# The output projection of an attention kernel, for two token pairs at once with stationary weights

## The chip, the core and the metric

The kernel runs on one core of a Trainium2 chip. TensorE multiplies matrices, VectorE (DVE in the rows), ScalarE (ACT) and GpSimd (POOL) do elementwise work, SyncE (SP) issues transfers. Each engine takes its instructions in program order; they meet through semaphores. The metric is the device time of one execution in microseconds (µs), less is better.

## The reference

128 sequences of 64 tokens with 128 features go through one cross-attention (16 heads of 64, causal) and a mixture of 8 experts of which each token takes two:

```
x1 = x + softmax(q k^T / 8, causal) v @ Wo + bo     # q from layernorm(x), k and v from ctx
xn = layernorm(x1)
z  = layernorm(xn) * ln_g + ln_b
w  = top-2 of softmax(z @ rW + rb), normalised to 1
out = x1 + xn + sum over e of w[e] * (gelu(z @ W1[e] + b1[e]) @ W2[e] + b2[e])
```

`Wo` has 1024 rows and 128 columns. What matters here is that the routing of a token needs its finished attention row.

## The kernel before

The work is written out by hand, engine by engine, with semaphores between them; there is no planner. Two sequences make a *pair* (128 tokens, one per partition), four pairs a *group* (16 groups, 64 pairs). Attention runs over the groups, the experts follow as 71 tiles of 256 rows. In attention each engine has a function `group(g)` with a loop over the pairs i = 0 to 3 of the group; the names T, V, K, O, P, RZ, RL, RX are units of work that pass through a ring of five PSUM banks (`ring`), which ScalarE or VectorE empties. The order of `ORDER` is the same on all engines.

For pair n, at its turn i, TensorE does in this order: for even i the transposes of new inputs (`P`), half of the values (`V{i}0`), the scores, **the projection of pair n - 2** (`project`, line 1007), then key units `K{i}0` to `K{i}3` for later pairs with the transposes of the probabilities of pair n - 1 (`t_half`, line 975) between them, the other half of the values, and the product of probabilities and values of pair n - 1 (`attend`, line 992). At i = 2 it also turns the routing rows `zrow` of the group before (`r_transposes`, line 929) and multiplies them by the router (line 945), at i = 3 it counts ranks (lines 957 to 965). The third pass of the second value half waits until ScalarE has copied the transposed probabilities (line 746).

The projection has eight matmuls in fp32 (sixteen records in the trace, two for each), which sum over the 1024 rows of `Wo`. The heads' output `oT` is the stationary side, `Wo` moves, so that the result stands with tokens on partitions, as `xs` does:

```
for j in range(H // 2):
    last = pe.matmul(o_ps[:, 0:D], oT[:, j, :], wo_s[:, j, :], start=(j == 0), stop=(j == H // 2 - 1))
last.then_inc(att_ps, 1)
```

VectorE takes, for pair n: at i = 0 the input statistics and masks of the next group; for even i the low part of new inputs (`in_l`, line 1244), without which the key unit `K{i}0` of TensorE does not start; the row maximum and shift of both halves of the scores (lines 1256, 1258); `add_attention(n - 2)` (line 1249), which adds the projection to `xs`; at i = 1 the statistics of the finished rows of the group before (`norm_stats`, `twice_normed`, lines 1186 to 1197); at i = 3 `route_c` (from line 1338), which reads the ranks out of PSUM; then `normalize_half` twice (lines 1264 to 1268) after ScalarE's exponential. At i = 2 and 3 there are also routing steps (`route_b`, `route_a`).

GpSimd waits for the statistics of i = 1 (line 545), centres and scales those rows into `zrow` (line 554) and scatters rows of earlier groups to memory in between (line 605). ScalarE empties the ring, takes the exponentials (line 765) and lays the mask into the score banks.

Of the kernel before, what the change touches and what calls it, by code (L numbers as in the profile page):

```python
# [35 lines left out]
P = 128  # L36
# [70 lines left out]
def xattn_ffn_kernel(nc, x, ctx_in, mask, Wq, Wk, Wv, Wo, bo, ln_g, ln_b, rW, rb, W1, b1, W2, b2, out):  # L107
# [30 lines left out]
    with ExitStack() as es:  # L138
# [19 lines left out]
        oT = sb("oT", [P, H // 2, P])  # L158
# [125 lines left out]
        o_ps = bank[7]  # L284
        vec_at, rb_at, b1_at = (bank[7][:, at:at + n] for at, n in ((0, E * FC + 2), (32, E), (64, E * FC)))
# [22 lines left out]
        att_ps = sem("att_ps")  # L308
        att_ok = sem("att_ok")
# [390 lines left out]
        def _(act):  # L700
# [55 lines left out]
            def heads_unit(gr, name):  # L756

                act.wait_ge(unit, gr.done(name))
                b = int(name[2])
                act.activation(oT[:, :, S * b:S * b + S], ring[gr.bank(name)].rearrange("p (j q) -> p j q", q=S),  # L760
                               ACT.Copy).then_inc(act_ev, 1)

# [10 lines left out]
            def group(g, first=False, last=False):  # L773
                gr, r = group_of(g, first, last), g - 1
                for i in range(GP):
# [7 lines left out]
                    if keyed:  # L783
                        key_unit(gr, f"K{i}0")
                    exp_half(n, par, 1)
# [103 lines left out]
        def _(pe):  # L889
# [106 lines left out]

            def project(n, taken):

                pe.wait_ge(act_ev, taken)
                if isinstance(n, int) and n == 0:  # L1000
                    pe.wait_ge(ld_w[3], 16)
                    pe.wait_ge(fold_ok, 1)
                    pe.wait_ge(w1_ok, 3)
                else:
                    pe.wait_ge(att_ok, n)
                for j in range(H // 2):
                    last = pe.matmul(o_ps[:, 0:D], oT[:, j, :], wo_s[:, j, :], start=(j == 0), stop=(j == H // 2 - 1))  # L1007
                last.then_inc(att_ps, 1)
# [50 lines left out]
            def group(g, first=False, last=False):  # L1059
                gr, r = group_of(g, first, last), g - 1  # L1060
                kept = start if first else group_of(0, True) if isinstance(g, int) and g == 1 else group_of(g - 1)
                for i in range(GP):
# [10 lines left out]
                    if not (first and i < 2):  # L1073
                        project(n - 2, gr.done(f"O{i - 1}1", 0) if i else kept.done("O31", 0))
# [4 lines left out]
                    if not (first and i == 0):  # L1079
                        t_half(gr, f"T{i}0", n - 1, 1 - par, 0)  # L1080
                    if keyed:
# [100 lines left out]
        def _(dve):  # L1182
# [64 lines left out]
            def add_attention(n):  # L1247
                dve.wait_ge(att_ps, n + 1)
                dve.tensor_tensor(xs[:, n, :], o_ps[:, 0:D], xs[:, n, :], ALU.add).then_inc(att_ok, 1)

# [187 lines left out]
            def group(g, first=False, last=False):  # L1438
# [3 lines left out]
                for i in range(GP):  # L1442
# [20 lines left out]
                    if not (first and i < 2):  # L1463
                        if i == 2:
                            dve.wait_ge(bo_ok, g + 1)
                        add_attention(n - 2)
                    if i == 1 and not first:
                        dve.wait_ge(att_ok, GP * g)
# [210 lines left out]
```

## Time and profile before

| | |
|---|---|
| runs | 923.42, 926.0, 928.19 µs, median 926.0 |
| profiled execution | 929.36 µs, its span 927.6 µs |
| busy in the span | TensorE 848.8, VectorE 739.0, ScalarE 607.4, GpSimd 506.3 µs |
| TensorE in the projection (line 1007) | 1024 records, 134.6 µs busy |
| attention | to about 693 µs; one group takes 41.2 µs (309.80, 350.98, 392.16) |
| mean granted clock of TensorE | 0.973 of 2.4 GHz |

The span runs from the first to the last instruction; the execution's own time is 1.8 µs longer. Busy time of TensorE counts overlapping instructions once, and ends of matmuls are modelled, so that the distance from one start to the next says more than a duration. In a timeline, a bracket at the end of a row gives the idle time of the engine ahead of it, and what released it.

### The profile page before, as it was taken

What the parts mean: (1) busy time and instruction counts of PE and PEld (TensorE: products, weight loads), DVE (VectorE), ACT (ScalarE), POOL (GpSimd) and SP (SyncE); (2) the same over time, 40 slices, a digit from 0 to 9 for tenths busy, and PEclk for the clock granted to TensorE, in tenths of its full rate; (3) what the DMA queues carried; (4) which work ended last, traced back from release to release, by engine and by line L of the source; (5) the groups of instructions that cost most, each with busy time, mean ns of one, the idle gap of its engine ahead of it and who ended that gap; (6) DMA issues with size and microseconds to landing.
All of it is one profiled execution on the core that took longest, in us unless ns stands there. A gap on an engine that the chain in (4) does not pass through costs nothing.

```text
span 927.6 us, 36120 instructions
## 1 busy us (share of the span) xinstructions
PE 848.8 (92%) x13368; PEld 744.7 (80%) x13368; DVE 739.0 (80%) x2238; ACT 607.4 (65%) x1317; POOL 506.3 (55%) x601
## 2 busy tenths in 40 slices
PE   8999899999999999999999999999868878888870
PEld 5888798888988898898889888898767767776650
DVE  5897689898988989898888989897948876566874
ACT  5677667776777677767766777677626535455763
POOL 3732545464645536464644546463435777777771
PEclk9899999999999999999999999999979999999995
DMA  9100101011010101011010101000012443335866
GB/s 290 53 25 3 40 12 41 6 40 32 20 34 11 40 6 40 9 42 31 14 37 9 40 6 40 26 14 15 11 47 67 128 107 102 95 102 170 232 194 215
DMA packets 55669, 56.71 MB, mean 61 GB/s; under 512 B 7335, under 2 KB 48593, under 8 KB 55601
## 3 DMA queue, kind: packets, MB, share of 16 engines
q1 hardware_dynamic: 46651, 37.94, 14.5%
q0 software_dynamic: 8640, 17.84, 5.6%
q8 instruction: 35, 0.57, 0.2%
q14 instruction: 33, 0.27, 0.1%
q10 hardware_dynamic: 310, 0.08, 0.1%
HBM read 32.62 MB, written 23.23 MB: 60 GB/s over the span
## 4 chain that ended last, share of the span: by engine, by line
PE 58%; DVE 13%; issue 10%; ACT 7%; POOL 5%; DMA 3%; DVEq 1%; SPq 1%; ACTq 0%; POOLq 0%
PE bank L1007 11%; PE bank L892 8%; PE bank L896 8%; PE bank L893 8%; PE bank L1023 6%; PE bank L992 6%; POOL mixed L694 5%; PE bank L975 5%; ACT kf L718 2%; ACT pT L746 2%; PE bank L945 2%; DMA mixed<-kf,ix_i 1%; DVE mx L1256 1%; DVE pr L1258 1%; PE bank L920 1%
## 5 line engine op out<-in xcount | busy, mean ns | idle before, releaser
L892 PE MATMUL bank<-in_h,Ah 128*128 128x256 f32 x654 | 207.8, 318 | 17.5 <-DVE Al L1546 17.3
L765 ACT ACTIVATE pr<-pr 128x512 f32<-128x512 f32 x128 | 80.8, 631 | 190.0 <-DVE pr L1258 190.0
L694 POOL DMA_INDIRECT mixed<-kf,ix_i x142 | 143.6, 1011 | 45.3 <-issue 38.3
L718 ACT ACTIVATE kf<-bank 128x512 f32<-128x512 f32 x256 | 157.2, 614 | 1.7 <-PE bank L896 0.6
L892 PEld LDWEIGHTS bank<-in_h,Ah 128*128 128x128 f32 x654 | 124.7, 191 | 25.8 <-DVE Al L1546 22.6
L896 PE MATMUL bank<-in_h,Al 128*128 128x256 f32 x512 | 144.6, 282 | 0.0
L893 PE MATMUL bank<-in_l,Ah 128*128 128x256 f32 x512 | 144.4, 282 | 0.0
L605 POOL DMA_INDIRECT slots<-zrow,slot_ix x120 | 122.4, 1020 | 31.3 <-issue 23.6
L540 POOL TENSOR_TENSOR idle_p<-half 128x1 f32<-128x1 f32 x114 | 39.5, 347 | 179.6 <-DVE slot_ix L1349 156.7
L1007 PE MATMUL bank<-wo_s,oT 128*128 128x128 f32 x1024 | 134.6, 286 | 2.5 <-ACT oT L760 2.5
L1268 DVE TENSOR_TENSOR pr<-pr,ri 128x512 f32<-128x512 f32 x128 | 126.6, 989 | 4.4
L1007 PEld LDWEIGHTS bank<-wo_s,oT 128*128 128x128 f32 x1024 | 122.2, 196 | 7.0 <-ACT oT L760 2.8
L545 POOL TENSOR_TENSOR rs<-ve,half 128x4 f32<-128x4 f32 (+1 forms) x32 | 43.5, 1361 | 111.6 <-DVE ve L1197 81.7
L1256 DVE TENSOR_REDUCE mx<-bank 128x8 f32<-128x512 f32 x128 | 87.3, 682 | 21.2 <-PE bank L1023 21.0
L893 PEld LDWEIGHTS bank<-in_l,Ah 128*128 128x128 f32 x512 | 97.9, 191 | 0.0
L896 PEld LDWEIGHTS bank<-in_h,Al 128*128 128x128 f32 x512 | 97.2, 190 | 0.0
L1150 PE MATMUL bank<-kf,pr 128*128 128x128 f32 x568 | 83.0, 290 | 12.8 <-ACT pr L843 12.8
L1258 DVE TENSOR_TENSOR pr<-bank,mx 128x512 f32<-128x512 f32 x128 | 88.5, 691 | 4.4
L1150 PEld LDWEIGHTS bank<-kf,pr 128*128 128x128 f32 x568 | 69.5, 193 | 23.8 <-ACT pr L843 19.1
L1023 PEld LDWEIGHTS bank<-kf 64*64 64x64 f32 x4096 | 67.2, 136 | 24.0 <-issue 24.0
L1264 DVE TENSOR_REDUCE sm<-pr 128x8 f32<-128x512 f32 x128 | 86.5, 675 | 0.0
L992 PEld LDWEIGHTS bank<-pT,vf 64*64 64x64 f32 x4096 | 66.3, 136 | 19.6 <-issue 18.5
(190 smaller groups left out, 1920.8 us busy)
## 6 DMA issues: line engine op xcount, KB each, us to landing
kf<-slots SPq DMA_DIRECT2D x71, 130.0 KB, 2.2
kf<-mixed SPq DMA_DIRECT2D x12, 512.0 KB, 5.7
xs<-in_x_dram SPq DMA_DIRECT2D x16, 256.0 KB, 3.3
c_in<-in_ctx_dram SPq DMA_DIRECT2D x16, 256.0 KB, 3.0
out_dram<-xs SPq DMA_DIRECT2D x16, 256.0 KB
mixed<-kf,ix_i POOLq DMA_INDIRECT x142
vf<-mixed SPq DMA_DIRECT2D x4, 512.0 KB, 4.9
slots<-zrow,slot_ix POOLq DMA_INDIRECT x120
```

The costliest lines, as they stand in the source:

```text
L605: pool.indirect_dma_start(out=slots, out_offset=bass.IndirectOffsetOnAxis(ap=ix[:, k, t:t + 1], axis=0), in_=rows[:, t, :], in_offset=None ...
L694: pool.indirect_dma_start(out=mixed, out_offset=bass.IndirectOffsetOnAxis(ap=ix_i[buf][:, j:j + 1], axis=0), in_=y_sb[buf][:, j, :], in_of ...
L718: act.activation(kfs[par][:, 2 * u:2 * u + 2, :], ring[gr.bank(name)].rearrange("p (h t) -> p h t", h=2), ACT.Copy).then_inc(act_ev, 1)
L892: pe.matmul(ps, lh, rh, start=True, stop=False)
L893: pe.matmul(ps, lh, rl, start=False, stop=False)
L896: return pe.matmul(ps, ll, rh, start=False, stop=True)
L992: last = pe.matmul(into[b][place, S * j:S * j + S], vf[par][seq, 2 * j + h2, :], pT[seq, j, 64 * (h2 ^ b):64 * (h2 ^ b) + 64], start=True, ...
L1007: last = pe.matmul(o_ps[:, 0:D], oT[:, j, :], wo_s[:, j, :], start=(j == 0), stop=(j == H // 2 - 1))
L1023: last = pe.matmul(s_ps[b][place, S * j:S * j + S], kfs[par][dims, j, toks], kfs[par][dims, H // 2 + j, toks], start=False, stop=True, ski ...
L1150: last = pe.matmul(into[:, j, :], hid[deep][:, c, j * P:(j + 1) * P], w_f[deep][:, c * D:(c + 1) * D], start=False, stop=(c == FC - 1), sk ...
L1258: dve.tensor_tensor(by_seq(par, t), src, mx[:, par, hs].unsqueeze(2).to_broadcast([P, 8, S]), ALU.subtract).then_inc(shifted, 1)
L1268: dve.tensor_tensor(by_seq(par, t), by_seq(par, t), ri[:, par, hs].unsqueeze(2).to_broadcast([P, 8, S]), ALU.mult).then_inc(probs, 1)
```

## The change

Two pairs are projected together at odd i (pairs n - 3 and n - 2); nothing is projected at even i. `Wo` is now stationary and `oT`, widened to two pairs, moves with 256 columns. The result has features on partitions, so ScalarE copies it to the new tile `oD` (`turned_copy`), and two transposes of TensorE (`project_back`) turn it, after the first transposes of the probabilities. VectorE adds 256 columns at once (`add_two`), after both normalising halves, and the statistics at i = 1 stand behind it. In odd pairs ScalarE takes the second exponential, then the copy, ahead of the first key unit. The last two pairs keep the old projection.

```
-        oT = sb("oT", [P, H // 2, P])
+        oT = sb("oT", [P, H // 2, 2 * P])
+        oD = sb("oD", [P, 2 * P])
...
+        turned_ps, rows_ps = bank[7][:, 0:2 * P], bank[7][:, 2 * P:4 * P]
...
-                act.activation(oT[:, :, S * b:S * b + S], ring[gr.bank(name)].rearrange("p (j q) -> p j q", q=S),
+                at = P * (1 - int(name[1]) % 2) + S * b
+                act.activation(oT[:, :, at:at + S], ring[gr.bank(name)].rearrange("p (j q) -> p j q", q=S),
                                ACT.Copy).then_inc(act_ev, 1)
+
+            def turned_copy(m):
+
+                act.wait_ge(prj_ps, m)
+                act.activation(oD[:, :], turned_ps, ACT.Copy).then_inc(prj_ok, 1)
...
-                    if keyed:
-                        key_unit(gr, f"K{i}0")
-                    exp_half(n, par, 1)
+                    if i % 2 == 1 and not (first and i == 1):
+                        exp_half(n, par, 1)
+                        turned_copy(2 * g + i // 2)
+                        if keyed:
+                            key_unit(gr, f"K{i}0")
+                    else:
+                        if keyed:
+                            key_unit(gr, f"K{i}0")
+                        exp_half(n, par, 1)
...
+            def project_two(taken, first=False):
 
                 pe.wait_ge(act_ev, taken)
...
+                for j in range(H // 2):
+                    last = pe.matmul(turned_ps, wo_s[:, j, :], oT[:, j, :], start=(j == 0), stop=(j == H // 2 - 1))
+                last.then_inc(prj_ps, 1)
+
+            def project_back(n, m, first=False):
+
+                pe.wait_ge(prj_ok, m)
+                if not first:
                     pe.wait_ge(att_ok, n)
+                for t in range(2):
+                    last = pe.transpose(rows_ps[:, t * P:(t + 1) * P], oD[:, t * P:(t + 1) * P], ident[:, :])
+                last.then_inc(att_ps, 2)
...
-                    if not (first and i < 2):
-                        project(n - 2, gr.done(f"O{i - 1}1", 0) if i else kept.done("O31", 0))
+                    projects = i % 2 == 1 and not (first and i == 1)
+                    if projects:
+                        project_two(gr.done(f"O{i - 1}1", 0), first=first)
...
                         t_half(gr, f"T{i}0", n - 1, 1 - par, 0)
+                    if projects:
+                        project_back(n - 3, 2 * g + i // 2, first=first)
...
+            def add_two(n):
+                dve.wait_ge(att_ps, n + 2)
+                two = xs[:, bass.ds(n, 2), :]
+                dve.tensor_tensor(two, rows_ps.rearrange("p (t d) -> p t d", d=D), two, ALU.add).then_inc(att_ok, 2)
...
-                    if not (first and i < 2):
-                        if i == 2:
-                            dve.wait_ge(bo_ok, g + 1)
-                        add_attention(n - 2)
-                    if i == 1 and not first:
-                        dve.wait_ge(att_ok, GP * g)
-                        norm_stats(lambda t: xs[:, r * GP + t, :], norm[1], s1_ok, r)
-                        twice_normed(r)
                     if i == 3 and not first:
                         dve.wait_ge(unit, gr.done("RX"))
                         route_c(r, ring[gr.bank("RX")], dve_ev)
                     normalize_half(n, par, 0)
                     normalize_half(n, par, 1)
+                    if i % 2 == 1 and not (first and i == 1):
+                        if i == 3:
+                            dve.wait_ge(bo_ok, g + 1)
+                        add_two(n - 3)
+                    if i == 1 and not first:
+                        dve.wait_ge(att_ok, GP * g)
+                        norm_stats(lambda t: xs[:, r * GP + t, :], norm[1], s1_ok, r)
+                        twice_normed(r)
```

The first place is VectorE in pair 1 of a group (group 1, which is written out without a loop). Before, from the last shift of the scores (`pr<-bank,mx`) on: the addition, the statistics (`st`, `mv`, `ve`), then normalising (`sm`, `ri`, `pr<-pr,ri`).

```order
L1258 TENSOR_TENSOR pr<-bank,mx 128x8x64
L1249 TENSOR_TENSOR xs<-bank,xs 128x128
L1186 BN_STATS st<-xs 128x6 x4
L1189 MEMSET idle 128x1
L1191 BN_AGGR mv<-st 128x2 x4
L1193 TENSOR_SCALAR ve<-mv 128x4
L1197 TENSOR_SCALAR ve<-mv 128x4
L1264 TENSOR_REDUCE sm<-pr 128x8
L1266 RECIPROCAL ri<-sm 128x8
L1268 TENSOR_TENSOR pr<-pr,ri 128x8x64
```

After the change, from the row behind the same shift on (line numbers of the changed kernel are higher):

```order
L1302 TENSOR_REDUCE sm<-pr 128x8
L1304 RECIPROCAL ri<-sm 128x8
L1306 TENSOR_TENSOR pr<-pr,ri 128x8x64
L1302 TENSOR_REDUCE sm<-pr 128x8
L1304 RECIPROCAL ri<-sm 128x8
L1306 TENSOR_TENSOR pr<-pr,ri 128x8x64
L1287 TENSOR_TENSOR xs<-bank,xs 128x256
L1219 BN_STATS st<-xs 128x6 x4
L1222 MEMSET idle 128x1
L1224 BN_AGGR mv<-st 128x2 x4
L1226 TENSOR_SCALAR ve<-mv 128x4
L1230 TENSOR_SCALAR ve<-mv 128x4
```

The addition and the five rows of statistics, which stood ahead of the six rows of normalising, stand behind them, and the addition has 256 columns.

The second place is TensorE in pair 3 of the same group, from the projection to the counting of ranks (`chosen_b`); between them stand the key units (`in_h,Ah` and the like) and the transposes of the probabilities (`ident,pr`). Before:

```order
L1007 MATMUL bank<-wo_s,oT 128x128 x8
L892 MATMUL bank<-in_h,Ah 128x256
L893 MATMUL bank<-in_l,Ah 128x256
L896 MATMUL bank<-in_h,Al 128x256
L892 MATMUL bank<-in_h,Ah 128x256
L893 MATMUL bank<-in_l,Ah 128x256
L896 MATMUL bank<-in_h,Al 128x256
L975 MATMUL bank<-ident,pr 128x128 x4
L892 MATMUL bank<-in_h,Ah 128x256
```

After:

```order
L1020 MATMUL bank<-oT,wo_s 128x256 x8
L907 MATMUL bank<-in_h,Ah 128x256
L908 MATMUL bank<-in_l,Ah 128x256
L911 MATMUL bank<-in_h,Al 128x256
L907 MATMUL bank<-in_h,Ah 128x256
L908 MATMUL bank<-in_l,Ah 128x256
L911 MATMUL bank<-in_h,Al 128x256
L990 MATMUL bank<-ident,pr 128x128 x4
L1029 MATMUL bank<-ident,oD 128x128 x2
L907 MATMUL bank<-in_h,Ah 128x256
```

The eight matmuls have become twice as wide with the sides exchanged, and two transposes of `oD` have come in behind those of the probabilities; the ranks follow behind both.

The third place is VectorE at the end of pair 3, from the ranks (`rt<-bank,next_slot`) to the end of the pair, after which the statistics of the next group's inputs follow. Before, with the addition ahead of the ranks:

```order
L1249 TENSOR_TENSOR xs<-bank,xs 128x128
L1338 TENSOR_TENSOR rt<-bank,next_slot 128x32
L1340 TENSOR_TENSOR next_slot<-bank,next_slot 128x8
L1343 TENSOR_TENSOR rt<-rt 128x32 x2
L1347 TENSOR_REDUCE rq<-rt 128x4 x2
L1349 CAST slot_ix<-rq 128x8
L1264 TENSOR_REDUCE sm<-pr 128x8
L1266 RECIPROCAL ri<-sm 128x8
L1268 TENSOR_TENSOR pr<-pr,ri 128x8x64
L1264 TENSOR_REDUCE sm<-pr 128x8
L1266 RECIPROCAL ri<-sm 128x8
L1268 TENSOR_TENSOR pr<-pr,ri 128x8x64
```

After:

```order
L1376 TENSOR_TENSOR rt<-bank,next_slot 128x32
L1378 TENSOR_TENSOR next_slot<-bank,next_slot 128x8
L1381 TENSOR_TENSOR rt<-rt 128x32 x2
L1385 TENSOR_REDUCE rq<-rt 128x4 x2
L1387 CAST slot_ix<-rq 128x8
L1302 TENSOR_REDUCE sm<-pr 128x8
L1304 RECIPROCAL ri<-sm 128x8
L1306 TENSOR_TENSOR pr<-pr,ri 128x8x64
L1302 TENSOR_REDUCE sm<-pr 128x8
L1304 RECIPROCAL ri<-sm 128x8
L1306 TENSOR_TENSOR pr<-pr,ri 128x8x64
L1287 TENSOR_TENSOR xs<-bank,xs 128x256
```

The ranks stand ahead of normalising as before; the addition has moved from ahead of the ranks to the end of the pair.

## Rows read from the trace of the kernel before

**Rows 1.** The page, engines: busy µs, share of the span, instructions.
```profile
PE 848.8 (92%) x13368; PEld 744.7 (80%) x13368; DVE 739.0 (80%) x2238; ACT 607.4 (65%) x1317; POOL 506.3 (55%) x601
```

**Rows 2.** Window, one group: length; PE, PEld, DVE, ACT, POOL busy; clock; DMA; GB/s.
```profile
350.98:392.16 41.18, 41.03 (x756) 36.66 (x757) 35.89 (x100) 29.76 (x62) 21.90 (x26) 1.00 0.08 25
```

**Rows 3.** Timeline of TensorE, pairs 2, 3 and 0: start, µs, operation, tile, count.
```profile
331.73 2.05 PE L1007 MATMUL bank<-wo_s,oT 128*128 128x128 f32 x16
333.54 0.36 PE L892 MATMUL bank<-in_h,Ah 128*128 128x256 f32 x1
...
334.69 0.37 PE L892 MATMUL bank<-in_h,Ah 128*128 128x256 f32 x1
...
335.48 0.60 PE L975 MATMUL bank<-ident,pr 128*128 128x128 f32 x4
335.91 0.60 PE L929 MATMUL bank<-ident,zrow 128*128 128x128 f32 x4
...
339.86 1.06 PE L945 MATMUL bank<-rW_g,z2T 128*128 128x8 f32 x8
340.78 0.48 PE L892 MATMUL bank<-Vh,in_h 128*128 128x512 f32 x1
...
342.74 2.05 PE L1007 MATMUL bank<-wo_s,oT 128*128 128x128 f32 x16
...
355.16 0.36 PE L892 MATMUL bank<-in_h,Ah 128*128 128x256 f32 x1
...
359.22 0.40 PE L893 MATMUL bank<-Vl,in_h 128*128 128x512 f32 x1
359.50 0.47 PE L896 MATMUL bank<-Vh,in_l 128*128 128x512 f32 x1
```

**Rows 4.** Groups by line: copies and additions of 256 columns out of PSUM.
```profile
L1546 DVE TENSOR_TENSOR Al<-bank,in_h 128x256 fp32r<-128x256 f32 x71 | 30.0, 423 | 7.1 <-ACT in_h L836 6.3
...
L836 ACT ACTIVATE in_h<-bank 128x256 fp32r<-128x256 f32 x71 | 27.4, 387 | 19.2 <-PE bank L1127 19.1
```

**Rows 5.** Timeline of VectorE, pair 1.
```profile
366.05 0.28 DVE L1249 TENSOR_TENSOR xs<-bank,xs 128x128 f32 x1
...
367.89 0.16 DVE L1197 TENSOR_SCALAR ve<-mv 128x4 f32<-128x4 f32 x1
367.96 0.68 DVE L1264 TENSOR_REDUCE sm<-pr 128x8 f32<-128x512 f32 x1
...
369.52 0.68 DVE L1264 TENSOR_REDUCE sm<-pr 128x8 f32<-128x512 f32 x1
```

**Rows 6.** Timeline of GpSimd, end of pair 1 and pair 2.
```profile
327.02 1.67 POOL L545 TENSOR_TENSOR rs<-ve,half 128x8 f32<-128x8 f32 x1 [4.58 <-DVE ve L1197]
...
334.59 1.03 POOL L554 TENSOR_TENSOR zrow<-xp,rs 128x512 f32<-128x512 f32 x1 [1.49 <-DMA slots<-zrow,slot_ix]
```

**Rows 7.** Timeline of VectorE, pair 3 into pair 0.
```profile
345.99 0.69 DVE L1258 TENSOR_TENSOR pr<-bank,mx 128x512 f32<-128x512 f32 x1
...
347.31 0.19 DVE L1338 TENSOR_TENSOR rt<-bank,next_slot 128x32 f32<-128x32 f32 x1 [0.43 <-PE bank L965]
...
354.24 0.68 DVE L1256 TENSOR_REDUCE mx<-bank 128x8 f32<-128x512 f32 x1
```

**Rows 8.** Timeline of ScalarE, pair 0.
```profile
355.68 0.63 ACT L765 ACTIVATE pr<-pr 128x512 f32<-128x512 f32 x1 [2.63 <-DVE pr L1258]
356.22 0.58 ACT L753 ACTIVATE vf<-bank 128x512 f32<-128x512 f32 x1
...
358.64 0.62 ACT L746 ACTIVATE pT<-bank 128x512 f32<-128x512 f32 x1
```

**Rows 9.** Windows around two idles of TensorE, columns as in rows 2.
```profile
99.90:102.60 2.70, 0.00 (x0) 0.00 (x0) 2.39 (x13) 1.70 (x5) 1.86 (x3) 0.93 0.12 42
102.70:105.60 2.90, 2.90 (x30) 2.15 (x34) 1.15 (x3) 0.60 (x1) 1.54 (x3) 0.50 0.08 18
...
742.60:744.60 2.00, 0.00 (x0) 0.00 (x0) 1.50 (x6) 0.00 (x0) 1.70 (x2) 1.00 0.71 149
```

More of the change, by code:

```diff
@@ L308, in xattn_ffn_kernel @@
         att_ps = sem("att_ps")
+        prj_ps, prj_ok = sem("prj_ps"), sem("prj_ok")
         att_ok = sem("att_ok")
@@ L995, in attend @@
                                 last.then_inc(unit, 1)
-            def project(n, taken):
+            def project_two(taken, first=False):
                 pe.wait_ge(act_ev, taken)
-                if isinstance(n, int) and n == 0:
+                if first:
                     pe.wait_ge(ld_w[3], 16)
@@ L1003, in project @@
                     pe.wait_ge(w1_ok, 3)
-                else:
-                    pe.wait_ge(att_ok, n)
+                for j in range(H // 2):
[4 more added lines that the diff above has]
+                if not first:
+                    pe.wait_ge(att_ok, n)
+                for t in range(2):
+                    last = pe.transpose(rows_ps[:, t * P:(t + 1) * P], oD[:, t * P:(t + 1) * P], ident[:, :])
+                last.then_inc(att_ps, 2)
+            def project(n, taken):
+                pe.wait_ge(act_ev, taken)
+                pe.wait_ge(att_ok, n)
                 for j in range(H // 2):
-                    last = pe.matmul(o_ps[:, 0:D], oT[:, j, :], wo_s[:, j, :], start=(j == 0), stop=(j == H // 2 - 1))
+                    last = pe.matmul(o_ps[:, 0:D], oT[:, j, P * (n % 2):P * (n % 2) + P], wo_s[:, j, :], start=(j == 0), stop=(j == H // 2 - 1))
                 last.then_inc(att_ps, 1)
```

## The prediction

> **What bounds the kernel now.** I read the table of engines first: TensorE is busy 848.8 of 927.6 µs [rows 1]. Then the windows, one per group of four pairs: in the group from 350.98 to 392.16 µs TensorE is busy 41.03 of 41.18 µs, VectorE 35.89, ScalarE 29.76 [rows 2]. So in attention TensorE is the bound, with 0.15 µs of air per group, and any wait it gets is paid in full. Then the timelines of the four engines over one period (pair 2 begins at 329.30, pair 3 at 340.78, pair 0 at 350.98, pair 1 at 360.99). What the reader is to look for there is not TensorE's own work, which hardly changes, but by how much TensorE arrives *after* the data it needs, at two places:
>
> - The transposes of the routing rows in pair 2 (L929) start at 335.91; the rows they turn (zrow) are finished by GpSimd at 334.59 + 1.03 = 335.62 [rows 3, 6]. The reserve is 0.29 µs less the way of the semaphore. That way is at most 0.29; I take 0.15, so the reserve is about 0.14 µs.
> - The key unit of pair 0 (355.16) needs the low part of the new inputs, which VectorE finishes just ahead of its row maximum at 354.24 [rows 3, 7]: a reserve of about 0.9 µs.
>
> **The change on TensorE.** Removed per two pairs: two projections of 331.73 to 333.54 = 1.81 µs each, 3.62 [rows 3]. Added: 16 records (two for each of the eight matmuls) whose moving side is 256 columns instead of 128, and two 128x128 transposes. No fp32 record of 256 columns is in the trace. Upper bound: a 512-column record took 0.28 µs to its successor (359.22 to 359.50, a small wait in it), 16 × 0.28 = 4.5 µs. Lower bound: eight records with only eight moving columns took 339.86 to 340.78, 0.115 each, as much as the 128-column records at 0.113; if that is a floor for loading weights and 256 columns still fit in it, 16 × 0.115 = 1.84 µs [rows 3]. I take the same price per column as now, 16 × 0.226 = 3.62 µs, since the known wide records lie nearer to it. The transposes: four of the same shape took 335.48 to 335.91, so 0.11 each, 0.22 [rows 3]. TensorE: 3.62 + 0.22 − 3.62 = +0.22 µs per two pairs.
>
> The Trainium skill, page "TensorE: Matmul & The Clock Gate", section "Part 4: PE-mode transpose", gives about 275 ns for a 128x128 transpose in a kernel; the rows have one starting every 0.11 µs, so 275 is a duration and not the rate. By the page's figure the two would cost 0.55 instead of 0.22, an estimate of +0.33 in each odd pair, some 4 µs over the kernel where it lies on the path.
>
> More important is where the work goes. Odd pairs now hold both projections (+1.81 + 0.22 ≈ +2.0 µs), even pairs none (−1.81).
>
> **ScalarE.** One copy of 128x256 out of PSUM per two pairs, 0.39 µs [rows 4]; ScalarE has 11 µs of air per group [rows 2], but the copy stands behind the second exponential, and TensorE's transposes wait for it (below).
>
> **First place: the statistics move behind the softmax (pair 1).** Now the addition follows the shifts at 366.05, and the variances that GpSimd waits for are out with the operation at 367.89. After the change both normalising halves come first (367.96 to 369.52, 1.56 each, 3.12 µs) [rows 5], and the addition is twice as wide: 0.42 as the 128x256 subtraction out of PSUM against 0.28 [rows 4, 5], +0.15. The exponential has come by then (pair 1's own start is unchanged). So the variances are 3.27 µs late. GpSimd sits idle for them (4.58 µs before 327.02, released by VectorE), and from there to the finished zrow is 335.62 − 327.02 = 8.6 µs of its own work and of its scatters [rows 6], nothing of which the change touches. TensorE comes to L929 only 2.0 − 1.81 = 0.2 µs later than now. So L929 starts 3.27 − 0.14 = **3.1 µs later**, 2.9 of it idle. Bounds: the second multiplication varies with what GpSimd does beside it; 2.8 to 3.6.
>
> **Second place: ranks, normalising, addition, next inputs (pair 3 into pair 0).** VectorE takes the ranks (L1338) ahead of normalising, and waits for TensorE's L965 there already now (0.43 µs at 347.31) [rows 7]. In the changed order TensorE comes to L965 later: the projection +1.81, the transposes +0.22, and a wait for the copied sum. That wait: shift done at 345.99 + 0.69 = 346.68 [rows 7], exponential 0.54 to the next issue (355.68 to 356.22) [rows 8], copy 0.39, 0.15 for the semaphore: 347.8. TensorE is through its key unit and first transposes at 342.74 + 3.62 + 1.15 (333.54 to 334.69) [rows 3] = 347.5, so it waits 0.3. Sum +2.3. Behind the ranks VectorE then has the two halves and, new, the wide addition (0.35 to the next start), before the statistics, masks and low part of the next group: the maximum of 354.24 moves by 2.3 + 0.35 = 2.65 µs relative to pair 3's start. Everything in pair 0 follows from it: exponential 355.68, transposed probabilities copied at 358.64, TensorE's third value pass, which needs them, 359.50 [rows 3, 8]. That TensorE has 1.81 µs less to do in pair 0 does not help: it waits about 1.4 µs at the key unit and 0.8 at the third pass. So pair 1 starts **2.6 µs later**. Bounds: with 4.5 µs of projection 3.3; with 1.84 still 2.6, since the copy behind the exponential comes at 347.8 either way. What a 256-column record costs therefore hardly enters the result.
>
> **The clock.** The one idle of TensorE of this size in attention, before 102.67, was followed by 2.9 µs at half clock (0.50, 1.2 of 2.4 GHz), which cost 1.45 µs; an idle of 2.05 µs at 742.6 left the clock at 1.00 [rows 9]. The new idle of 2.9 µs lies at or above the first. Neither bound is excluded (never, or in each group); I take half of the groups.
>
> **Sum.** The first place recurs in groups 2 to 14, 13 × 3.1 = 40; group 15, which has no keys in its later pairs and waits elsewhere, gets about 2; group 1 has no earlier rows to scatter, its zrow comes early. The second place: 13 × 2.6 = 34 (from group 1 into 2 TensorE stands idle now, which absorbs it). The odd pairs of the first groups and the tail: 1. Clock: 6.5 × 1.45 = 9. Together 86 µs. The profiled execution took 929.4 µs (span 927.6), 3.4 above the median of 926.0; 926 + 86 = **1012 µs**. FFN is not touched and moves back as a whole.
>
> **Rivals.**
> 1. *Only one place comes* (a reserve that I missed, as a GpSimd step that now overlaps): 926 + 35 to 40 = 961 to 966 µs. Against it: both waits stand in the rows with their releasers and repeat from group to group.
> 2. *TensorE's work decides, the waits stay hidden.* At my price 31 × 0.22 = +7, 933 µs. Against it: the reserves would have to be over 2.6 and 3.3 µs; they are 0.9 and 0.14.
> 3. *Faster: weights are the price of a record.* The 0.115 of eight columns against 0.113 of 128 speaks for a floor of that kind. Then a wide record costs no more, each two pairs save 3.62 − 1.84 − 0.22 = 1.56 µs, and 31 × 1.56 = 48: 878 µs. It decides only if zrow's reserve in pair 2 is over 3.3 µs, which the 0.29 of the rows contradicts; with the waits as they stand a cheaper record gains nothing. The same follows from the Trainium skill, page "TensorE: Matmul & The Clock Gate", section "LDWEIGHTS (loading the stationary operand)": a load's time goes by the stationary's columns, here 128 either way. The equal spacing agrees with that, and whether 256 fp32 columns still hide beneath it no row shows.
> 4. *The clock falls in every group*: 9 more, 1021; *never*: 1003. Both are inside the forecast.
>
> **How the numbers follow.** Forecast with both waits 0.82, one wait 0.08, rival 2 0.04, rival 3 0.03, and 0.03 for something above 1045. The range takes in the forecast with its bounds (13 × (2.8 + 2.6) = 70 without the clock, 996; 13 × (3.6 + 3.3) + 19 = 109, 1035) and most of the one-wait case: 964 to 1040. About 0.5% is what a measurement of this kernel can tell from no change. Faster 0.03; within 0.5% 0.03; slower 0.94.
>
> **What would show it.** In the profile after: TensorE idle of 2 to 3 µs before the transposes of zrow, released by GpSimd, with VectorE's second variance operation behind the normalising; VectorE idle of some 2 µs before the ranks in pair 3; TensorE waiting for VectorE's low part at the first key unit of pair 0; a group of about 47 µs instead of 41.2; ScalarE's copy of the sum directly behind the second exponential; stretches at 0.50 in attention if the clock term is right. The wide records would show 0.226 apart. It is wrong if the group stays near 41 to 42 µs, which would mean that zrow does not follow the variances by a fixed 8.6 µs.

## The result and the profile after

The changed kernel takes 1016.3 us (median of 10 runs, 1013.0 to 1019.7); the kernel before 925.9 (10 runs, 921.9 to 928.6). The ratio is 1.098, 95% interval 1.096 to 1.100. The profiled execution of the changed kernel took 1017.1 us, span 1015.3; against the 929.4 of before that is 87.7 more.

First the page after: its table of engines (against [rows 1]), and the line of engines of its chain that ended last (the work followed back from the last instruction, at each step to what released it).

```profile
PE 879.2 (87%) x12934; PEld 755.0 (74%) x12934; DVE 725.4 (71%) x2207; ACT 635.4 (63%) x1348; POOL 502.6 (49%) x601
...
DVE 26%; PE 20%; issue 17%; POOL 11%; DMA 5%; ACT 4%; DVEq 2%; POOLq 0%; ACTq 0%; SPq 0%
```

TensorE's busy share falls from 92% to 87% of a longer span: it waits. In the chain of before it held 58% and VectorE 13%; now VectorE holds 26% and TensorE 20%. So the end is no longer set by one engine, but by work handed to and fro. Two of the added waits, from the view of waits (engine, line, what was waited for; us in total, times, longest):

```profile
PE bank L944 <- POOL zrow L557: 35.0, 13, 2.7
...
PE bank L907 <- DVE in_l L1277: 21.5, 14, 2.6
```

The second count holds some waits outside this place too. Now one group, from pair 1 to the next pair 1, and one TensorE idle in pair 2 with the 2.8 us behind it (columns as in rows 2):

```profile
390.58:438.40 47.82, 42.82 (x728) 37.22 (x729) 34.74 (x98) 31.63 (x63) 21.59 (x26) 0.96 0.08 22
417.50:420.20 2.70, 0.05 (x1) 0.00 (x0) 2.56 (x7) 2.48 (x6) 1.31 (x1) 0.91 0.07 25
420.29:423.10 2.81, 2.81 (x14) 2.81 (x15) 0.51 (x1) 1.50 (x3) 2.73 (x3) 0.50 0.00 0
423.20:426.20 3.00, 3.00 (x79) 2.53 (x77) 0.00 (x0) 2.43 (x6) 0.01 (x1) 1.00 0.00 0
```

The first line answers to [rows 2]: 47.82 us instead of 41.18, TensorE busy 42.82. The other three are before, in and behind the half clock: TensorE does nothing for 2.7 us, then works at 0.50, then at 1.00. In each of groups 2 to 14 such an idle (2.25 us in group 2, 2.72 to 2.74 in the others) is followed by a stretch at 0.50.

How the group grew is best seen in where pairs 1 and 3 begin, by TensorE's first projection record in them (us, medians over groups 2 to 14 of the profiled run of each kernel, worked out from the trace; the last column is the sum of the two before it; the experiments stand here too, for the sections below):

| kernel | pair 1 to 3 | pair 3 to 1 | group |
|---|---|---|---|
| before | 20.92 | 20.27 | 41.19 |
| after | 25.36 (mean 25.27) | 22.69 | 48.05 |
| e1, before with late statistics | 23.79 | 20.29 | 44.08 |
| e2, after, ranks late | 25.38; 23.89 where the clock stays | 21.82 | 47.20 |
| e3, after, statistics earlier | 22.95 | 22.68 | 45.63 |
| e4, after, idle filled | 23.89 | 22.70 | 46.59 |
| e5, after, old form for two pairs | 25.29 | 22.31 | 47.60 |
| e6, after, e2 and e3 together | 23.01 | 21.81 | 44.82 |
| e7, after, half the projection | 25.12 | 22.69 | 47.81 |
| e8, before, new form pair by pair | 21.63 | 21.09 | 42.72 |
| e9, e6 with the old form | 22.02 | 21.22 | 43.24 |
| e10, e9, statistics in the old place | 22.10 | 21.23 | 43.33 |

TensorE's timeline after, pairs 1, 2, 3 and 0 (answers to [rows 3]):

```profile
403.07 3.72 PE L1020 MATMUL bank<-oT,wo_s 128*128 128x256 f32 x16
...
407.78 0.38 PE L1029 MATMUL bank<-ident,oD 128*128 128x128 f32 x2
407.92 0.36 PE L907 MATMUL bank<-in_h,Ah 128*128 128x256 f32 x1
...
420.29 1.09 PE L944 MATMUL bank<-ident,zrow 128*128 128x128 f32 x4 [2.73 <-POOL zrow L557]
...
433.16 0.44 PE L1029 MATMUL bank<-ident,oD 128*128 128x128 f32 x2
...
442.39 0.38 PE L907 MATMUL bank<-in_h,Ah 128*128 128x256 f32 x1 [1.54 <-DVE in_l L1277]
...
446.61 0.40 PE L908 MATMUL bank<-Vl,in_h 128*128 128x512 f32 x1
447.43 0.47 PE L911 MATMUL bank<-Vh,in_l 128*128 128x512 f32 x1 [0.42 <-ACT pT L749]
```

Pair 1's projection in the kernel before, to compare:

```profile
321.79 2.05 PE L1007 MATMUL bank<-wo_s,oT 128*128 128x128 f32 x16
```

Read it from pair 1's start at 403.07. The transposes of zrow (L944) come at 420.29, 17.22 later; before, L929 came 14.12 after pair 1's start (335.91 less 321.79, where its first projection record stands). So that place is 3.10 later, and TensorE is idle for 2.73 ahead of it, put down to GpSimd's zrow. The 16 wide records go from 403.07 to 406.44, 0.216 apart (median). The two transposes (L1029) are 0.14 ahead of the next start. At 442.39 the key unit of pair 0 waits 1.54 for VectorE's low part, and the third value pass behind it 0.42 for ScalarE's copy of the transposed probabilities. Behind the waits for zrow and for the low part stand VectorE and GpSimd (GpSimd answers to [rows 6], VectorE to [rows 5, 7]):

```profile
408.96 0.42 DVE L1287 TENSOR_TENSOR xs<-bank,xs 128x256 f32 x1
...
410.95 0.16 DVE L1230 TENSOR_SCALAR ve<-mv 128x4 f32<-128x4 f32 x1
...
434.97 0.19 DVE L1376 TENSOR_TENSOR rt<-bank,next_slot 128x32 f32<-128x32 f32 x1 [2.80 <-PE bank L980]
...
441.57 0.68 DVE L1277 TENSOR_TENSOR in_l<-bank,in_h 128x512 fp32r<-128x512 f32 x1
```

```profile
411.26 1.69 POOL L548 TENSOR_TENSOR rs<-ve,half 128x8 f32<-128x8 f32 x1 [8.23 <-DVE ve L1230]
...
418.83 1.31 POOL L557 TENSOR_TENSOR zrow<-xp,rs 128x512 f32<-128x512 f32 x1 [1.46 <-DMA slots<-zrow,slot_ix]
```

The addition (L1287) now starts at 408.96, after both normalising halves; the variances are out with the operation at 410.95, 8.04 after pair 1's start at its end, where it was 5.04 before (367.89 + 0.16 [rows 5], less 363.01, where the projection of that pair starts); GpSimd, idle for 8.23 us where it was 4.58, starts at 411.26 and has zrow at 418.83 + 1.31 = 420.14. In pair 3 VectorE stands 2.80 for the ranks of TensorE (0.43 before), and everything behind it is late by that. ScalarE's copy of the sum (answers to [rows 4, 8]):

```profile
432.20 0.63 ACT L774 ACTIVATE pr<-pr 128x512 f32<-128x512 f32 x1 [0.21 <-DVE pr L1296]
432.74 0.36 ACT L770 ACTIVATE oD<-bank 128x256 f32<-128x256 f32 x1
```

It stands directly behind the second exponential and ends at 433.10; TensorE's transposes start at 433.16, after a wait of some 0.24 us.

### The profile page after: what moved, and what is told of

It is laid out like the page before. It is cut to its first block, busy times and chain, and to the rows that moved or that the text cites. A ratio compares the mean times of both kernels' runs of the same rounds, so it can differ in the third digit from the quotient of the medians.

```text
span 1015.3 us, 35223 instructions
## 1 busy us (share of the span) xinstructions
PE 879.2 (87%) x12934; PEld 755.0 (74%) x12934; DVE 725.4 (71%) x2207; ACT 635.4 (63%) x1348; POOL 502.6 (49%) x601
## 4 chain that ended last, share of the span: by engine, by line
DVE 26%; PE 20%; issue 17%; POOL 11%; DMA 5%; ACT 4%; DVEq 2%; POOLq 0%; ACTq 0%; SPq 0%
POOL mixed L697 5%; DVE mx L1294 4%; DVE sm L1302 3%; PE bank L1007 3%; PE bank L911 3%; PE bank L907 3%; DMA slots<-zrow,slot_ix 3%; PE bank L908 3%; DVE pr L1296 2%; POOL rs L548 2%; PE bank L1053 2%; DMA mixed<-kf,ix_i 2%; POOL zrow L557 2%; DVE st L1219 2%; PE bank L960 2%
## 5 line engine op out<-in xcount | busy, mean ns | idle before, releaser
L907 PE MATMUL bank<-in_h,Ah 128*128 128x256 f32 x654 | 218.3, 334 | 41.0 <-DVE in_l L1277 21.5
L907 PEld LDWEIGHTS bank<-in_h,Ah 128*128 128x128 f32 x654 | 132.0, 202 | 53.0 <-issue 26.1
L908 PE MATMUL bank<-in_l,Ah 128*128 128x256 f32 x512 | 151.1, 295 | 0.0
L911 PE MATMUL bank<-in_h,Al 128*128 128x256 f32 x512 | 150.8, 295 | 0.0
L543 POOL TENSOR_TENSOR idle_p<-half 128x1 f32<-128x1 f32 x114 | 32.5, 285 | 217.3 <-DVE slot_ix L1387 200.3
L1020 PE MATMUL bank<-oT,wo_s 128*128 128x256 f32 x496 | 116.5, 388 | 0.0
L1306 DVE TENSOR_TENSOR pr<-pr,ri 128x512 f32<-128x512 f32 x128 | 112.3, 878 | 4.4
L908 PEld LDWEIGHTS bank<-in_l,Ah 128*128 128x128 f32 x512 | 104.6, 204 | 0.8
L911 PEld LDWEIGHTS bank<-in_h,Al 128*128 128x128 f32 x512 | 104.2, 204 | 0.0
L1020 PEld LDWEIGHTS bank<-oT,wo_s 128*128 128x128 f32 x496 | 92.5, 192 | 13.7
```

The costliest lines, as they stand in the source:

```text
L907: pe.matmul(ps, lh, rh, start=True, stop=False)
L908: pe.matmul(ps, lh, rl, start=False, stop=False)
L911: return pe.matmul(ps, ll, rh, start=False, stop=True)
L1020: last = pe.matmul(turned_ps, wo_s[:, j, :], oT[:, j, :], start=(j == 0), stop=(j == H // 2 - 1))
L1306: dve.tensor_tensor(by_seq(par, t), by_seq(par, t), ri[:, par, hs].unsqueeze(2).to_broadcast([P, 8, S]), ALU.mult).then_inc(probs, 1)
```

## The experiments

Theory: the loss comes from the order of the work. VectorE's statistics, put behind the softmax, make GpSimd's zrow and TensorE late in pair 2 (place one); ranks, which TensorE now reaches later, hold up VectorE in pair 3 (place two); an idle of place one brings the half clock. Rival: the work in its new form (wide records, ScalarE's copy, the transposes) or the clock alone.

**e1: place one without the change.** In the kernel before, only pair 1's addition and statistics are moved.

```diff
-                    if not (first and i < 2):
+                    if i > 1 or (i == 0 and not first):
...
                     normalize_half(n, par, 0)
                     normalize_half(n, par, 1)
+                    if i == 1 and not first:
+                        add_attention(n - 2)
+                        dve.wait_ge(att_ok, GP * g)
+                        norm_stats(lambda t: xs[:, r * GP + t, :], norm[1], s1_ok, r)
+                        twice_normed(r)
```

> The kernel before, with one thing of the change: in pair 1 VectorE's addition and the statistics behind it stand after both normalising halves; projection, ScalarE and all else as before. Theory (the statistics' late place delays zrow, and TensorE waits for it in pair 2): variances 3.1 us later, an idle of TensorE of 2.5 to 3 us before the transposes of zrow in 13 or 14 groups, and behind it 1.1 to 1.4 us of half clock where the clock falls; 926 + 13 x 3.0 = 965 without the clock, 980 with it. Rival (the wide records, the copy and the transposes are what costs): no change, 926.

Measured: 973.9 (969.1 to 975.9), ratio 1.052 (1.046 to 1.058), +48 us. TensorE's timeline, then windows of two idles with what follows:

```profile
394.95 1.09 PE L929 MATMUL bank<-ident,zrow 128*128 128x128 f32 x4 [2.83 <-POOL zrow L554]
```

```profile
348.10:350.90 2.80, 0.00 (x0) 0.01 (x1) 2.70 (x5) 1.43 (x3) 1.19 (x2) 1.00 0.07 24
351.00:354.00 3.00, 3.00 (x43) 2.60 (x47) 0.33 (x1) 2.42 (x5) 2.67 (x3) 1.00 0.00 0
392.20:394.90 2.70, 0.00 (x0) 0.00 (x0) 2.60 (x5) 1.37 (x3) 1.13 (x2) 0.85 0.07 25
394.95:398.00 3.05, 3.05 (x15) 3.05 (x16) 0.41 (x1) 1.73 (x4) 2.74 (x3) 0.50 0.00 0
```

Place one makes half of the loss on its own, with the projection in its old form. Idles of the same size at the same place leave the clock at 1.00 in one group and bring 0.50 in the next; it fell in 4 of 13 groups.

**e2: place two undone.** In the changed kernel the ranks are taken behind both halves.

```diff
-                    if i == 3 and not first:
-                        dve.wait_ge(unit, gr.done("RX"))
-                        route_c(r, ring[gr.bank("RX")], dve_ev)
                     normalize_half(n, par, 0)
                     normalize_half(n, par, 1)
+                    if i == 3 and not first:
+                        dve.wait_ge(unit, gr.done("RX"))
+                        route_c(r, ring[gr.bank("RX")], dve_ev)
```

> The changed kernel, with VectorE's reading of the ranks in pair 3 after normalising instead of ahead of it. Theory (normalising is held up behind a wait for TensorE's ranks, and the low part of the next inputs with it): VectorE normalises in the time in which it now idles, the low part is ready 1.2 us or more earlier than the key unit of pair 0 asks for it, TensorE's wait of 1.54 us there goes; the wait of the third value pass of pair 0 (0.7 us) stays, since ScalarE's chain from the scores sets it. 13 x 1.2 to 1.5 = 16 to 20 us less, 996 to 1000. Rival (the wide records and transposes): no change, 1016.

Measured: 997.4 (993.6 to 998.4), ratio 1.075 (1.069 to 1.082), 19 less than the change. VectorE goes from normalising into the ranks without an idle; TensorE's waits in pair 0 are now others, and smaller (the key unit's 1.54 for in_l is gone):

```profile
381.06 0.69 DVE L1306 TENSOR_TENSOR pr<-pr,ri 128x512 f32<-128x512 f32 x1
381.67 0.18 DVE L1376 TENSOR_TENSOR rt<-bank,next_slot 128x32 f32<-128x32 f32 x1
```

```profile
390.39 0.39 PE L907 MATMUL bank<-in_h,Ah 128*128 128x256 f32 x1 [0.46 <-ACT vf L756]
...
393.04 0.47 PE L911 MATMUL bank<-Vh,in_l 128*128 128x512 f32 x1 [0.42 <-ACT pT L749]
```

Pair 3 to pair 1 falls from 22.69 to 21.82 and not to 20.27: 13 × 0.87 = 11 of the 19 us, so this undoes about a third of place two. Another 3 come from three groups in which the clock did not fall (the mean from pair 1 to 3 is 25.05 instead of 25.27). This run also prices the clock: ten groups with a fall take 25.37 to 25.43 from pair 1 to 3, the three without 23.89, so a fall costs 1.5 there.

**e3: place one undone as far as it goes.** The addition and the statistics of pair 1 stand between the halves.

```diff
                     normalize_half(n, par, 0)
+                    if i == 1 and not first:
+                        add_two(n - 3)
+                        dve.wait_ge(att_ok, GP * g)
+                        norm_stats(lambda t: xs[:, r * GP + t, :], norm[1], s1_ok, r)
+                        twice_normed(r)
                     normalize_half(n, par, 1)
```

> The changed kernel, with the wide addition and the statistics of pair 1 between the two normalising halves instead of behind both. Theory: the addition then waits for the transposed sum (it lands about 7.1 us after the pair's start, the first half ends at 6.7), the variances come 1.1 us earlier, the idle of 2.73 us before the transposes of zrow shrinks to about 1.6, and at that size the clock does not fall: 13 x (1.1 + 1.1) = 29 less, 988; if the clock still falls, 1002. Rival (form of the projection): no change, 1016.

Measured: 987.1 (984.4 to 987.8), ratio 1.066 (1.060 to 1.072), 29 less than the change. VectorE, then TensorE:

```profile
393.86 0.69 DVE L1306 TENSOR_TENSOR pr<-pr,ri 128x512 f32<-128x512 f32 x1
395.39 0.42 DVE L1287 TENSOR_TENSOR xs<-bank,xs 128x256 f32 x1 [0.84 <-PE bank L1029]
```

```profile
406.43 0.63 PE L944 MATMUL bank<-ident,zrow 128*128 128x128 f32 x4 [1.45 <-ACT pT L749]
...
427.24 0.38 PE L907 MATMUL bank<-in_h,Ah 128*128 128x256 f32 x1 [1.53 <-DVE in_l L1277]
```

Half of normalising is 1.56 us, but the idle falls only from 2.73 to 1.45: VectorE is free at 394.55 and stands 0.84 for the transposes of the copied sum (L1029). So the new form has a price that nobody sees in the changed kernel, where the halves cover it. (The row names pT as releaser of L944, but the transposes wait for several semaphores; zrow is the late one, finished at 406.28, 0.15 ahead of them, as in the change with 420.14 and 420.29.) Behind this idle the clock stayed at 1.00 in all 13 groups. The 1.53 of place two is untouched; in pair 0 of group 11 it is 2.67, and there the clock fell, as it did in the change (2.63).

**e4: the idle filled.** TensorE does 20 unread multiplications ahead of the transposes of zrow.

```diff
                     if i == 2 and not first:
+                        pe.wait_ge(att_ok, GP * g)
+                        for _ in range(20):
+                            pe.matmul(turned_ps, warm_b[:, 0:P], warm_b[:, 0:2 * P], start=True, stop=True)
                         r_transposes(gr, r)
```

> The changed kernel, with twenty bf16 multiplications of 256 columns, whose result nobody reads, in TensorE's idle time before the transposes of zrow (about 2.2 us of the 2.73). Theory: the wait itself stays, zrow comes no sooner, but TensorE does not go to half clock behind it, so each of 13 groups gets back what the half clock costs, 1.1 us: 14 less, 1002, and the granted clock of attention is 1.00. Rival (the half clock falls on waits and costs nothing): no change, 1016.

Measured: 1004.3 (998.9 to 1004.7), ratio 1.082 (1.076 to 1.089), 12 less than the change. TensorE, and the window behind the idle:

```profile
414.17 2.35 PE L1121 MATMUL bank<-warm_b 128*128 128x256 bf16 x20
417.07 0.63 PE L944 MATMUL bank<-ident,zrow 128*128 128x128 f32 x4 [0.55 <-POOL zrow L557]
```

```profile
417.10:420.20 3.10, 3.10 (x47) 2.70 (x51) 0.49 (x1) 2.47 (x5) 2.83 (x3) 1.00 0.00 0
```

The wait remains (2.35 of filler and 0.55 idle), behind it the clock stays at 1.00, and a group is 1.38 shorter from pair 1 to 3 (25.27 less 23.89): 13 × 1.38 = 18. That the whole gains only 12 lies ahead of group 2, whose pair 1 starts at 120.19 us in this run and at 115.34 in the change; why was not followed further.

**e5: the old form for two pairs.** All stays where the change puts it, but both pairs are projected as before, into rows; no copy, no transposes back.

```diff
-                for j in range(H // 2):
-                    last = pe.matmul(turned_ps, wo_s[:, j, :], oT[:, j, :], start=(j == 0), stop=(j == H // 2 - 1))
...
+                for t in range(2):
+                    for j in range(H // 2):
+                        last = pe.matmul(rows_ps[:, t * P:(t + 1) * P], oT[:, j, t * P:(t + 1) * P], wo_s[:, j, :],
+                                         start=(j == 0), stop=(j == H // 2 - 1))
```

> The changed kernel with the old form of the projection: in odd pairs both projections one after the other, heads' output stationary, 128 columns of weights moving, straight into the place that VectorE adds; no copy by ScalarE, no transposes back. Order of VectorE as in the change. Theory (what costs is that the work is put into odd pairs and the addition and statistics behind normalising): TensorE saves 0.1 us per two pairs, the ranks come 0.3 to 0.5 us earlier in pair 3, zrow's place stays; 13 x 0.4 = 5 less, 1008 to 1014, the idle before the transposes of zrow still 2.7 to 3 us. Rival (the new form, with its copy and transposes, is what costs): back to 926 to 935.

Measured: 1011.2 (1010.0 to 1016.8), ratio 1.094 (1.089 to 1.099): the interval overlaps that of the change.

```profile
403.75 3.84 PE L1025 MATMUL bank<-wo_s,oT 128*128 128x128 f32 x32
...
420.87 0.63 PE L943 MATMUL bank<-ident,zrow 128*128 128x128 f32 x4 [2.72 <-POOL zrow L557]
```

The idle is the same, the clock fell 13 times of 13. The 32 old records take 3.59 us to the next start, the 16 wide ones 3.37.

**e7: the price of the projection.** Only four of its eight blocks are summed, 1.73 us of TensorE less per two pairs.

```diff
-                for j in range(H // 2):
-                    last = pe.matmul(turned_ps, wo_s[:, j, :], oT[:, j, :], start=(j == 0), stop=(j == H // 2 - 1))
+                for j in range(H // 4):
+                    last = pe.matmul(turned_ps, wo_s[:, j, :], oT[:, j, :], start=(j == 0), stop=(j == H // 4 - 1))
```

> The changed kernel with only four of the eight wide matmuls of each projection of two pairs (half of the sum over the heads is left out), TensorE saves 8 x 0.216 = 1.73 us per two pairs. Theory (two waits set the length of each half of a group, and in pair 3 the copy of the sum stands behind the second exponential): no gain but TensorE's longer idle, 1008 to 1022; with an idle of over 4 us before zrow the clock may stay low for longer. Rival (TensorE's own work in the projection decides): 30 x 1.73 = 52 less, 964.

Measured: 1013.7 (1009.0 to 1017.8), ratio 1.096 (1.091 to 1.102), no change.

```profile
427.73 0.44 PE L1029 MATMUL bank<-ident,oD 128*128 128x128 f32 x2 [1.80 <-ACT oD L770]
...
445.47 1.99 PE L1020 MATMUL bank<-oT,wo_s 128*128 128x256 f32 x8
...
449.40 0.43 PE L1029 MATMUL bank<-ident,oD 128*128 128x128 f32 x2 [0.79 <-ACT oD L770]
...
462.51 1.09 PE L944 MATMUL bank<-ident,zrow 128*128 128x128 f32 x4 [3.26 <-POOL zrow L557]
```

The time goes into waits for ScalarE's copy (1.80 in pair 3, 0.79 in pair 1) and a longer one for zrow (3.26). So TensorE's own work in the projection does not set the time here: less of it gains nothing.

**e6: both places.** The edits of e2 and e3 together.

> The changed kernel with both mends of VectorE's order: ranks behind normalising, and addition and statistics of pair 1 between the halves. Theory: the two places are independent, so the gains add: 19 + 29 = 48 less than the changed kernel, 966 to 972; what is left over 926 is an idle of 1.5 us before the transposes of zrow and the third value pass of even pairs. Rival (one wait hides the other): 985 to 990, as with the better of the two alone.

Measured: 972.1 (968.4 to 976.1), ratio 1.050 (1.046 to 1.055), 44 less than the change; e2 and e3 alone gave 19 and 29. One group, and TensorE's waits left in it:

```profile
382.90:427.70 44.80, 41.78 (x735) 36.08 (x729) 36.77 (x97) 31.37 (x62) 22.02 (x27) 1.00 0.07 24
```

```profile
399.21 0.63 PE L944 MATMUL bank<-ident,zrow 128*128 128x128 f32 x4 [1.46 <-ACT pT L749]
...
421.55 0.39 PE L907 MATMUL bank<-in_h,Ah 128*128 128x256 f32 x1 [0.49 <-ACT vf L756]
...
424.20 0.47 PE L911 MATMUL bank<-Vh,in_l 128*128 128x512 f32 x1 [0.43 <-ACT pT L749]
```

**e8: the new form alone.** In the kernel before each pair is projected by itself, weights stationary and 128 columns wide, with ScalarE's copy behind the first exponential and one transpose back; VectorE's order is that of before.

```diff
-                        project(n - 2, gr.done(f"O{i - 1}1", 0) if i else kept.done("O31", 0))
+                        project_one(n - 2, gr.done(f"O{i - 1}1", 0) if i else kept.done("O31", 0))
...
+                for j in range(H // 2):
+                    last = pe.matmul(turned_ps, wo_s[:, j, :], oT[:, j, :], start=(j == 0), stop=(j == H // 2 - 1))
...
+                act.activation(oD[:, :], turned_ps, ACT.Copy).then_inc(prj_ok, 1)
...
+                pe.transpose(o_ps[:, 0:D], oD[:, :], ident[:, :]).then_inc(att_ps, 1)
```

> The kernel before with the new form alone: weights stationary, the heads' output moving with 128 columns, for each pair at its old place; ScalarE copies 128 columns behind the first exponential, TensorE turns them back with one transpose behind the first transposes of probabilities; VectorE adds where it did. Theory (form costs little, place costs much): TensorE 0.11 us more per pair, ScalarE 0.3 us more ahead of the transposed probabilities, on which the third value pass of even pairs waits, and the addition some 0.6 us later; 0.8 to 1.6 us per group, 938 to 952. Rival (the form costs as much as the whole change): 1000 or more.

Measured: 946.5 (945.9 to 947.7), ratio 1.023 (1.020 to 1.026), +20.6.

```profile
407.21 2.05 PE L1017 MATMUL bank<-oT,wo_s 128*128 128x128 f32 x16
...
410.62 0.33 PE L1023 MATMUL bank<-ident,oD 128*128 128x128 f32 x1 [0.21 <-ACT oD L769]
```

The 16 records take as long as before; what is paid is a transpose in each pair, and a wait for the copy in three of four (0.21 in this row, up to 0.42).

**e9 and e10: the old form, two pairs at once, in good places.** e9 is e6 with the projection of e5; e10 moves pair 1's addition and statistics ahead of both halves again.

```diff
+                    if i == 1 and not first:
+                        add_two(n - 3)
+                        dve.wait_ge(att_ok, GP * g)
+                        norm_stats(lambda t: xs[:, r * GP + t, :], norm[1], s1_ok, r)
+                        twice_normed(r)
                     normalize_half(n, par, 0)
-                    if i == 1 and not first:
-                        add_two(n - 3)
-                        dve.wait_ge(att_ok, GP * g)
-                        norm_stats(lambda t: xs[:, r * GP + t, :], norm[1], s1_ok, r)
-                        twice_normed(r)
```

> The kernel with both pieces of VectorE's work moved as before (statistics of pair 1 between the normalising halves, ranks behind both halves), and the projection back in its old form, still two pairs at once. There the wide addition of pair 1 stood 0.77 us for the transposed sum, after VectorE was through the first half; products of the old form are ready about 3.7 us after the start of pair 1, which is before that. Theory (the new form costs time through ScalarE's copy, because the addition now waits for it): the addition comes 0.77 earlier, TensorE's idle before the transposes of zrow falls from 1.46 to about 0.7, 13 x 0.77 = 10 less, and 31 x 0.1 = 3 for the transposes: 957 to 963. Rival (the form does not matter, as when it was exchanged alone, minus 5): 966 to 971.

> The same, with addition and statistics of pair 1 ahead of both normalising halves, where they stood before the change. The addition then starts when the products are ready, 0.7 us earlier than behind the first half: the idle before the transposes of zrow is nearly gone. What is left over the kernel before is then only what it costs that one pair carries two projections and the next none: waits of about 1.5 us per group in pairs 0 and 2 (0.49 + 0.43 + 0.38 + 0.21 in the run with both pieces moved), 14 x 1.5 = 21, and the tail: 948 to 955. Rival (the unevenness costs nothing once the places are right): 926 to 932.

Measured: e9 951.9 (950.1 to 954.4), ratio 1.029 (1.026 to 1.032); e10 954.6 (950.8 to 957.3), ratio 1.031 (1.028 to 1.034). VectorE and TensorE of e9:

```profile
380.09 0.69 DVE L1302 TENSOR_TENSOR pr<-pr,ri 128x512 f32<-128x512 f32 x1
380.70 0.42 DVE L1283 TENSOR_TENSOR xs<-bank,xs 128x256 f32 x1
```

```profile
391.72 0.63 PE L943 MATMUL bank<-ident,zrow 128*128 128x128 f32 x4 [0.96 <-POOL zrow L557]
...
416.11 0.47 PE L910 MATMUL bank<-Vh,in_l 128*128 128x512 f32 x1 [0.42 <-ACT pT L749]
```

e9 is 20 less than e6, more than expected: besides the addition, which no longer waits, the 0.49 for vf in pair 0 no longer shows. Between e9 and e10 the place of the statistics makes 3 us, within their spread. In e10 the idle at L943 is nearly gone, as expected, but the later normalising makes the inputs late, and TensorE waits for them instead:

```profile
381.08 0.42 DVE L1283 TENSOR_TENSOR xs<-bank,xs 128x256 f32 x1 [1.15 <-PE bank L1025]
```

```profile
389.36 0.38 PE L906 MATMUL bank<-in_h,Ah 128*128 128x256 f32 x1 [0.56 <-DVE in_l L1273]
...
392.10 0.63 PE L943 MATMUL bank<-ident,zrow 128*128 128x128 f32 x4 [0.19 <-POOL zrow L557]
```

What is left, 26 to 28 us, is 13 × 2.1. In e9 1.10 of it lies from pair 1 to 3, nearly all of it the 0.96 at zrow (in e10 1.18, of which the 0.56 at the inputs and the 0.19 at zrow show), and 0.95 from pair 3 to 1. There pair 0 has no projection, is shorter on TensorE than the softmax chain beside it, and waits for that: 0.36 at a key unit and 0.59 at the third value pass, by the distance of the starts (the row shows 0.42 of idle). So the unevenness of the pairs cost 0.95 a group in pair 0; 1.5 was expected of pairs 0 and 2 together. The 954.6 of e10 lie in its forecast, but by other waits. This is read from the waits and was not tested by a run of its own: e9 and e10 also keep ScalarE's second exponential ahead of the first key unit in odd pairs, and the ranks behind normalising. No version beats the kernel before; the best with two pairs at once is 2.9% over it, the best with the new form 2.3%.

## Why the prediction came out, step by step

Predicted were 1012 us, measured 1016.3. The two places held in size; the clock did not.

- **First place** (3.1 a group, 40 in all). Held: L944 came 3.10 later in the group shown, and pair 1 to 3 without a fall is 23.89 − 20.92 = 2.97 longer (23.89 from e4 and the three groups of e2); 13 × 2.97 = 39. Two sizes inside missed and cancelled, which was luck: the variances came 3.00 later and not 3.27, and from GpSimd's start to the finished zrow, where the prediction saw nothing that the change touches, it took 8.88 instead of 8.6 (the operation itself 1.31 instead of 1.03). e1 shows the place alone, e3 undoes it in part.
- **Second place** (2.6 a group, 34 in all). 22.69 − 20.27 = 2.42, 13 × 2.42 = 31. The key unit of pair 0 waits 1.54 (1.4 predicted); the third value pass comes 0.82 after the second where 0.23 is usual, so it waits 0.6 instead of 0.8. VectorE's idle before the ranks is 2.80, 2.37 above the old 0.43 (2.3 predicted); the wait for the copied sum in it is 0.24 (0.3). e2 removes the wait of 1.54, but takes back only 0.87 of the 2.42, since waits of 0.46 and 0.42 for ScalarE stand there then. With the old form besides (e9) 1.47 are back; the last 0.95 is read from the rows, not undone.
- **The clock: the term that was mis-sized.** "I take half of the groups", 6.5 × 1.45 = 9. It fell in all 13, and a fall cost 25.27 − 23.89 = 1.38, so 13 × 1.38 = 18. Once more it fell in pair 0 of group 11, behind the second place, which the prediction did not reckon with. The rival "in each group", 1021, was the truth of this step.
- **What a wide record costs.** 0.226 was taken, 0.216 measured, between the bounds of 0.115 and 0.28; that it hardly enters the result, e7 shows. Rival 3 wanted the load to be the price of a record. The Trainium skill, page "TensorE: Matmul & The Clock Gate", section "LDWEIGHTS (loading the stationary operand)", lets a load's time go by the stationary's columns, which are 128 here either way; the moving side decides nevertheless, since the wide record takes nearly twice the 0.113 of a narrow one.

The sum by the measured terms is 39 + 31 + 18 = 88, against 87.7 between the two profiled executions; the predicted 86 came closer than its terms because the clock was 9 too small, the second place 3 too large, and 3 were given to the ends, for which nothing is left: from pair 1 of group 2 to pair 1 of group 15 the change takes 623.96 us and the kernel before 535.76, 88.2 more. That the forecast lies within 5 us of the result is in part this cancelling.

What the prediction did not see is what stands behind the two waits. It priced the copy and the transposes at 0.3 and 0.22. In the change that is right, since undoing them gives 5 us at most (e5). With the waits repaired the same undoing gives 20 (e6 to e9), as much as the form costs in the old order (e8, 20.6). So the loss of about 90 comes apart in this order: places, as far as they were undone, 44 (e6), then form 20 (e9), then 26 that two pairs at once leave. In another order the shares differ, as e5 shows.

## What to carry to other kernels

In a kernel whose bound engine has tenths of a microsecond of reserve against the others, ask of a fusion not what its instructions cost but how late the results are that others wait for: here the later statistics, the later ranks and the half clock behind the first made 39, 31 and 18 us, while half of the projection's matmuls left out (e7) gained nothing. Costs that wait in parallel do not add: undo them one at a time and in combination, as a part that looks free (5 us) can be worth 20 when the longer wait is gone. And two units of work at once leave every second stage short, so that a chain which was just hidden can come to light, as the waits of e9 in pair 0 suggest.

## What the runs showed of the hardware

- The size of an idle alone did not decide whether the clock fell. Idles of 2.2 to 2.9 us before the transposes of zrow were followed by 0.50 in 13 of 13 groups (the change, e5), 10 of 13 (e2) and 4 of 13 (e1), and idles of 3.1 to 3.3 (e7) in 12 of 13; idles of 1.3 to 1.7 (e3, e6) never. What decides among the longer ones was not settled.
- A record of 256 fp32 columns starts 0.216 after the one before, two of 128 columns 0.224: the price goes by columns, although one of 8 columns cost as much as one of 128 [rows 3].
